# Levels of odd heads written to the other half of a bank of their own, on a kernel that runs a delta-rule recurrence beside its projections

## The chip, the cores and the metric

One core of one Trainium2 chip. The metric is the device time of one execution in microseconds (us). The kernel before takes 7672.96 us, the median of 3 runs (7669.35 to 7677.0).

## The reference, cut to what matters

An audio tower: 64 signals of 20000 samples are cut into overlapping frames and projected (MDCT) to 128 features, which gives 64 steps for each of 158 frames (padded to 160). A block of "self-referential" attention follows, then a mixture of experts. The attention has a linear part and a recurrent part:

```
q, k, rk = softmax over D=64;  beta, rbeta = sigmoid
fw_step : W += (b * (v - W k)) k^T ;  z = W q           (64 steps, starts from W = 0)
rec_step: qh = softmax(h); R += (rb * (rv - R rk)) rk^T ;  h = z + R qh
out = x + hs W_out^T
ffn: 2 shared experts + top 2 of 8 routed experts, gelu, 512 hidden
```

There are 8 heads of 64 features, and 160 x 8 independent chains (frame and head). The first system (W) is linear with known inputs, so it is solved with matrix products; so is the part of the second (R) that doesn't hang on `h`. Only `qh = softmax(h)` is truly sequential: 64 steps, one after the other.

## The kernel before, in words

**Tiles.** 80 tiles of two frames: partitions 0 to 63 hold the 64 steps of the first frame, 64 to 127 those of the second. `CHAINS` names the two halves. In each tile PE (TensorE) projects, turns keys, makes the gram matrices `K K^T` of each head (`strict_grams`, L729, and `causal_grams`, L716, both through `gram`, L707, into the three banks `ab`), raises the masked matrices to powers (`product`, L767) and so solves both triangular systems into `X`. All of these are 64x64 matrix products, each on a quarter of the array: the quarter's rows are the partitions the operands lie in, its columns the partitions of PSUM that it writes. Products of two frames (`for w in CHAINS`) stand in turn in the program.

**Which quarter a product uses.** `gram` takes its operands from the partitions of the head (even heads 0 to 63, odd heads 64 to 127), and writes to the half of the frame: all even heads first, bank `ab[1]`, then all odd heads, bank `ab[2]`. Every other small product, `make_levels` (L844) among them, reads the half of frame `w` and writes the same half `w`.

**The levels.** At the end of a tile `make_levels` makes, for each head, the state R after 32, 40, 48 and 56 steps (`LEVELS`), from `rkrow` and `X[1]`: 4 levels x 8 heads x 2 frames = 64 products, each level into one bank of the `ring` of three PSUM banks. `take_ring` makes PE wait until the bank's last user has been copied out: with ring numbers 27 to 30 for the levels, level 0 waits for an earlier temporary, level 1 for `normedT`, level 2 for the read-out, and level 3 for the copy of level 0 (same bank). ACT (ScalarE) copies each bank to `level[n]` in SBUF (`copy_level`, L1150). The next tile's first product (`turn_first`, L795) takes the bank of level 3 and waits for its copy.

**The queue of SP.** All DMAs of this phase are issued by SP (SyncE), in the order of its program. In a tile (`body`, L610): the frames of the tile after next (`load_frames`, L562), `rk`, the residual, `u`, `z`, then `keep_rk` (L579), which waits until PE has made the last level, then `store_levels` (L585), two DMAs for each level, one for each frame. Behind them stands, where a group of eight recurrence steps ends, `end_octave` (L250): it stores `h` and, in some tiles, loads the next state (`SA` or `KU`, 2 MB for each half of the chains). Then comes the next tile's `load_frames`.

**The recurrence.** 16 tiles make a "pair" of groups of 128 chains. Once the 16 tiles are stored, `load_pair` (L632) waits for all their stores, and loads the first steps (`load_steps`, L237), the states and tails. The recurrence of this pair then runs beside the next 16 tiles: products on POOL (GpSimd), sums on DVE (VectorE), exponentials and some columns on ACT. Its parts are cut into the programs of the three engines at fixed places (`recur`, `beside_tile`), so that each engine alternates between its tile's work and the recurrence, in a fixed order. The order is written in the program; nothing decides it at run time. The first 16 tiles have no recurrence beside them, and the last pair's recurrence runs beside the feed-forward phase (from 5.22 ms on), which the change does not touch.

Of the kernel before, what the change touches and what calls it, by code (L numbers as in the profile page):

```python
# [12 lines left out]
S, NF = 64, 158  # L13
# [3 lines left out]
H, D = 8, 64  # L17
# [4 lines left out]
TILES = 80  # L22
# [5 lines left out]
PT = GROUP  # L28
# [380 lines left out]
def tiles_and_recurrence(nc, recurrence, frames_d, mdct_d, wslow_d, gamma_d, beta_d, masks_d, res_d, rk_d, u_d, z_d,  # L409
# [7 lines left out]
    with ExitStack() as ctx:  # L417
# [143 lines left out]
        def _(sp):  # L561
# [23 lines left out]
            def store_levels(i):  # L585
                for n in range(len(LEVELS)):
                    sp.wait_ge(ring_read, OWN_USES * i + own(LEVEL + n) + 1)
                    sp.sem_inc(held, 1)
                    for w in range(2):
                        sp.dma_start(s_d.rearrange("n (j w) h e d -> n w j e h d", w=2)[n, w, bass.ds(i, 1), :, :, :]  # L590
                                     .rearrange("j e h d -> (j e) h d"), level[n][w * S:(w + 1) * S, :, :])\
                            .then_inc(s_out, 16)
# [39 lines left out]
            def load_pair(x):  # L632
                for s in (rk_out, u_out, z_out):
                    sp.wait_ge(s, 32 * PT * (x + 1))
                    sp.sem_inc(held, 1)
                sp.wait_ge(s_out, 32 * len(LEVELS) * PT * (x + 1))
                sp.sem_inc(held, 1)
                recurrence.load(sp, x)
# [6 lines left out]
            sp.wait_ge(s_out, 32 * len(LEVELS) * TILES)  # L645
# [3 lines left out]
        def _(pe):  # L649
# [79 lines left out]
            def strict_grams(j, system):  # L729
# [3 lines left out]
                if system == 0:  # L733
# [8 lines left out]
                    gram(1, src, src, 0)  # L742
                    gram(2, src, src, 1)
# [100 lines left out]
            def make_levels(i):  # L844
                pe.wait_ge(rkrow_in, 16 * (i + 1))
                pe.wait_ge(x_ok, 12 * i + 12)
                for n, t in enumerate(LEVELS):
                    bank = take_ring(i, LEVEL + n)
                    pe.sem_inc(held_pe, 1)
                    for h in range(H):  # L850
                        for w in range(2):
                            rows = slice(w * S, w * S + t)
                            last = pe.matmul(bank[CHAINS[w], h * D:(h + 1) * D], rkrow[rows, h * D:(h + 1) * D],
                                             X[1][rows, h, :], start=True, stop=True)
                    last.then_inc(ring_full, 1)
# [227 lines left out]
        def _(act):  # L1083
# [66 lines left out]
            def copy_level(i, n):  # L1150
                if not (isinstance(i, int) and i == 0):
                    act.wait_ge(s_out, 32 * len(LEVELS) * i)
# [705 lines left out]
```

## Time and profile before

| | |
|---|---|
| median of 3 runs | 7672.96 us |
| the profiled execution's own time | 7666.26 us |
| its span | 7664.4 us |
| tiles 0 to 15, no recurrence beside them | 0 to 894 us |
| tiles 16 to 79, four pairs of 16 | 894 to 5216 us |
| feed-forward, last recurrence beside it | 5216 to 7664 us |
| TensorE clock granted, mean | 0.885 |
| longest wait of SP in the tile phase | 1688.5 us in 76 waits for POOL's `soft` |

### The profile page before, as it was taken

To read this page: it belongs to the slowest core of one execution; us is meant where nothing else is said; L and a number is where in the kernel's file an instruction comes from. 1 tells how busy PE (TensorE), PEld (TensorE's weight loads), DVE (VectorE), ACT (ScalarE), POOL (GpSimd) and SP (SyncE) were. 2 spreads that over 40 slices of the span, in tenths; PEclk is the share of its full clock that TensorE was granted. 3 is DMA by queue.
4 is the path that set the end of the run, shared out by engine and by line. 5 is a ranking of instruction groups with operands and counts; after the bars stand their busy time and mean duration, and the time that the engine had idled before them with its cause. 6 is when DMAs were issued, how large, how long until landed. Compare 5 with 4: busy or idle time off the path is not lost. (4 is left out here: it accounts for less than half of the span.)

```text
span 7664.4 us, 270488 instructions
## 1 busy us (share of the span) xinstructions
PE 6017.9 (79%) x110960; PEld 5269.7 (69%) x110960; DVE 4309.5 (56%) x8175; ACT 4626.2 (60%) x12586; POOL 4136.6 (54%) x1564
## 2 busy tenths in 40 slices
PE   8889788787688777787876887874777766778999
PEld 6777677666676666676666776673666665667888
DVE  2222277776676776676775777764455544543222
ACT  4444466666566666666665666665776666665444
POOL 0000078887488887488884788882455444441000
PEclk9999999898899988899888998886888888888999
DMA  2222322322322222322223223213001101000000
GB/s 44 47 47 45 104 50 44 95 68 39 102 50 66 68 67 40 104 52 63 68 69 96 49 47 93 68 38 123 18 19 41 42 13 39 16 13 16 17 20 10
DMA packets 778799, 404.41 MB, mean 53 GB/s; under 512 B 687242, under 2 KB 728468, under 8 KB 772116
## 3 DMA queue, kind: packets, MB, share of 16 engines
q1 hardware_dynamic: 777620, 387.35, 21.1%
q8 instruction: 903, 14.79, 0.8%
q14 instruction: 276, 2.26, 0.1%
HBM read 188.07 MB, written 178.19 MB: 48 GB/s over the span
## 5 line engine op out<-in xcount | busy, mean ns | idle before, releaser
L317 DVE TENSOR_REDUCE sums<-prod 128x64 f32<-128x4288 f32 (+31 forms) x640 | 1950.6, 3048 | 746.7 <-issue 468.9
L1568 PE MATMUL ffn_up<-ffn_x2T,ffn_w 128*128 128x256 f32 x3200 | 888.5, 419 | 398.9 <-ACT ffn_hid L1622 396.6
L290 POOL TENSOR_TENSOR prod<-SA,expo 128x3840 f32<-128x3840 f32 x160 | 1152.6, 7204 | 0.0
L290 POOL TENSOR_TENSOR prod<-KU,expo 128x3840 f32<-128x3840 f32 x160 | 1152.3, 7202 | 0.0
L1622 ACT ACTIVATE ffn_hid<-ffn_up,ffn_b 128x256 f32<-128x256 f32 x1600 | 690.9, 472 | 613.2 <-PE ffn_up L1568 605.1
L764 PE MATMUL xps<-X,PQ 64*64 64x64 f32 x20480 | 898.5, 231 | 119.0 <-ACT PQ L1131 88.3
L1568 PEld LDWEIGHTS ffn_up<-ffn_x2T,ffn_w 128*128 128x128 f32 x3200 | 595.9, 206 | 553.9 <-ACT ffn_hid L1622 479.4
L791 PE MATMUL ring<-PQ 64*64 64x64 f32 x20480 | 899.5, 227 | 96.5 <-ACT kqT L1116 71.1
L275 POOL TENSOR_TENSOR prod<-KU,expo 128x576 f32<-128x576 f32 (+11 forms) x240 | 708.0, 2964 | 490.5 <-ACT expo L379 490.0
L1579 PEld LDWEIGHTS ffn_dn<-ffn_w,ffn_hid 128*128 128x128 f32 x6400 | 900.6, 218 | 90.9 <-ACT ffn_hid L1622 48.8
L1579 PE MATMUL ffn_dn<-ffn_w,ffn_hid 128*128 128x128 f32 x6400 | 904.5, 302 | 52.5 <-ACT ffn_hid L1622 45.6
L764 PEld LDWEIGHTS xps<-X,PQ 64*64 64x64 f32 x20480 | 786.3, 145 | 207.7 <-issue 207.0
L791 PEld LDWEIGHTS ring<-PQ 64*64 64x64 f32 x20480 | 787.0, 143 | 103.8 <-issue 103.1
L288 POOL TENSOR_TENSOR tailprod<-tailKU,expo 128x64 f32<-128x64 f32 (+7 forms) x320 | 254.9, 796 | 994.4 <-ACT expo L379 994.4
L1127 ACT COPY PQ<-ring 128x512 f32<-128x512 f32 x960 | 553.3, 583 | 384.1 <-PE ring L791 382.5
L1697 DVE SCALAR_TENSOR_TENSOR ffn_acc<-ffn_dn,ffn_cw,ffn_acc 128x128 f32<-128x128 f32 x800 | 242.4, 344 | 933.2 <-PE ffn_dn L1579 932.7
L376 ACT ACTIVATE shift<-minus_max,einv 128x1 f32<-128x1 f32 x630 | 184.7, 293 | 886.2 <-DVE minus_max L321 885.4
L787 PE MATMUL ring<-PQ 64*64 64x64 f32 x15360 | 659.2, 223 | 59.2 <-ACT PQ L1127 39.3
L1278 POOL TENSOR_TENSOR soft<-expd,rowinv 128x512 f32<-128x512 f32 x240 | 248.8, 1050 | 846.3 <-DVE rowinv L976 846.3
L1138 ACT COPY X<-xps 128x512 f32<-128x512 f32 x960 | 559.6, 585 | 163.8 <-PE xps L764 158.8
L787 PEld LDWEIGHTS ring<-PQ 64*64 64x64 f32 x15360 | 571.9, 138 | 68.9 <-issue 67.7
L281 POOL TENSOR_TENSOR prod<-KU,scores 128x512 f32<-128x512 f32 (+11 forms) x240 | 556.9, 2370 | 89.6 <-DVE scores L303 89.3
(126 smaller groups left out, 10580.8 us busy)
## 6 DMA issues: line engine op xcount, KB each, us to landing
s_scratch<-level SPq DMA_DIRECT2D x640, 128.0 KB, 2.7
SA<-s_scratch SPq DMA_DIRECT2D x20, 2048.0 KB, 14.5
KU<-s_scratch SPq DMA_DIRECT2D x20, 2048.0 KB, 9.5
rk_scratch<-soft SPq DMA_DIRECT2D x160, 128.0 KB, 2.6
rkrow<-soft SPq DMA_DIRECT2D x80, 256.0 KB, 2.4
u_scratch<-X SPq DMA_DIRECT2D x160, 128.0 KB, 2.7
z_scratch<-zrow SPq DMA_DIRECT2D x160, 128.0 KB, 2.7
h_scratch<-Z SPq DMA_DIRECT2D x80, 256.0 KB, 2.9
```

The lines of the kernel that those rows point to most:

```text
L275: eng.tensor_tensor(self.key_rows(g, n), self.KU[g][:, 0, 0:n, :], self.expo[g][:].unsqueeze(1).to_broadcast([P, n, D]), ALU.mult).then_in ...
L281: eng.tensor_tensor(self.value_columns(g, t, m, n), self.KU[g][:, 1, m:n, :], self.scores[g][:, m:n].unsqueeze(2).to_broadcast([P, n - m, ...
L290: pool.tensor_tensor(self.value_columns(g, t, m, D), self.state_of(g, t)[:, m:D, :], self.expo[g][:, m:D].unsqueeze(2).to_broadcast([P, D ...
L317: dve.tensor_reduce(self.sums[g][:, t % 2, :], self.value_columns(g, t, 0, columns(t)).rearrange("p s d -> p d s"), AX_X, ALU.add).then_in ...
L764: return pe.matmul(xps[u // 2][w, h, :], Q[u][w, n, :], rhs, start=False, stop=last, skip_group_check=True)
L787: pe.matmul(bank[w, n * S:(n + 1) * S], Q[u][w, n, :], PW[u][w, n, :], start=True, stop=True)
L791: sq = pe.matmul(bank[w, (4 + n) * S:(5 + n) * S], PW[u][w, n, :], Q[u][w, n, :], start=True, stop=True)
L1127: act.copy(PQ[u][:].rearrange("p k n c -> p (k n c)"), ring[use % 3][:]).then_inc(ring_read, 1)
L1138: act.copy(X[s][:], xps[s][:]).then_inc(x_ok, 1)
L1568: pe.matmul(up[slot][:, 0:T], w1[:, e, f * P:(f + 1) * P], x2T[par][:], start=True, stop=True)\
L1579: last = pe.matmul(dn[e % 2][:, k * IN:(k + 1) * IN], hid[e % 2][:, f, k * P:(k + 1) * P], w2[:, e, f, :], start=(f == 0), stop=(f == FC - 1))
L1622: act.activation(hid[e % 2][:, f, :], up[n % 3][:, 0:T], ACT.Gelu, bias=b1[:, n:n + 1])\
```

## The change

Two things change on PE. `make_levels` now makes two levels at a time: the even heads of both levels go to one bank, the odd heads of both to another, and the products of odd heads write to the other half of the frame's (`CHAINS[(w + odd) % 2]`), so that four products in a row use four different quarters of the array. The first system's strict grams are written in turn, two products of an even head, two of an odd one, and no longer all even heads and then all odd ones.

What a bank holds is now different: the four even heads of two levels, or the four odd heads of two levels with the frames' halves exchanged. So `store_levels` needs for each bank four DMAs where it had two: (frame) x (level), each of 64 partitions x 4 heads x 64 elements, 64 KB. The semaphore `s_out` counts 64 where it counted 32. The number of products, their sizes, ACT's copies and the bytes stored are what they were.

```diff
             def store_levels(i):
                 for n in range(len(LEVELS)):
                     sp.wait_ge(ring_read, OWN_USES * i + own(LEVEL + n) + 1)
                     sp.sem_inc(held, 1)
+                    odd = n % 2
                     for w in range(2):
-                        sp.dma_start(s_d.rearrange("n (j w) h e d -> n w j e h d", w=2)[n, w, bass.ds(i, 1), :, :, :]
-                                     .rearrange("j e h d -> (j e) h d"), level[n][w * S:(w + 1) * S, :, :])\
-                            .then_inc(s_out, 16)
+                        rows = level[n][CHAINS[(w + odd) % 2], :, :].rearrange("p (m c) d -> p m c d", m=2)
+                        for m in range(2):
+                            dst = s_d.rearrange("n (j w) (c b) e d -> n w b j e c d", w=2, b=2)[
+                                n - odd + m, w, odd, bass.ds(i, 1), :, :, :].rearrange("j e c d -> (j e) c d")
+                            sp.dma_start(dst, rows[:, m, :, :]).then_inc(s_out, 16)
...
-                    gram(1, src, src, 0)
-                    gram(2, src, src, 1)
+                    pe.sem_inc(held_pe, 1)
+                    for c in range(H // 2):
+                        for odd, slot in ((0, 1), (1, 2)):
+                            rows = slice(odd * D, odd * D + D)
+                            for w in CHAINS:
+                                last = pe.matmul(ab[slot][w, c * S:(c + 1) * S], src[rows, c, w], src[rows, c, w],
+                                                 start=True, stop=True)
+                            if c == H // 2 - 1:
+                                last.then_inc(gram_full, 1)
...
-                for n, t in enumerate(LEVELS):
-                    bank = take_ring(i, LEVEL + n)
+                for n in range(0, len(LEVELS), 2):
+                    banks = [take_ring(i, LEVEL + n + odd) for odd in range(2)]
                     pe.sem_inc(held_pe, 1)
-                    for h in range(H):
-                        for w in range(2):
-                            rows = slice(w * S, w * S + t)
-                            last = pe.matmul(bank[CHAINS[w], h * D:(h + 1) * D], rkrow[rows, h * D:(h + 1) * D],
-                                             X[1][rows, h, :], start=True, stop=True)
-                    last.then_inc(ring_full, 1)
+                    for m, t in enumerate(LEVELS[n:n + 2]):
+                        for h in range(H):
+                            odd, column = h % 2, (m * H // 2 + h // 2) * D
+                            for w in range(2):
+                                rows = slice(w * S, w * S + t)
+                                last = pe.matmul(banks[odd][CHAINS[(w + odd) % 2], column:column + D],
+                                                 rkrow[rows, h * D:(h + 1) * D], X[1][rows, h, :], start=True, stop=True)
+                            if m == 1 and h >= H - 2:
+                                last.then_inc(ring_full, 1)
```

The other hunks only change 32 to 64 where `s_out` is waited for (in `load_pair`, in `copy_level` and at the phase's end).

On PE, the levels of one tile before, with the bank's number (`ring0`) and what the first product of each group waits for:

```order
L853 MATMUL ring0<-X1,rkrow 64x64 [waits ring_read,rkrow_in,x_ok]
L853 MATMUL ring0<-X1,rkrow 64x64 x15
L853 MATMUL ring1<-X1,rkrow 64x64 [waits normedT_ok]
L853 MATMUL ring1<-X1,rkrow 64x64 x15
L853 MATMUL ring2<-X1,rkrow 64x64 [waits ring_read]
L853 MATMUL ring2<-X1,rkrow 64x64 x15
L853 MATMUL ring0<-X1,rkrow 64x64 [waits ring_read]
L853 MATMUL ring0<-X1,rkrow 64x64 x15
```

and now, from the last products of levels 0 and 1 to the first of levels 2 and 3:

```order
L865 MATMUL ring0<-X1,rkrow 64x64 x2
L865 MATMUL ring1<-X1,rkrow 64x64 x2
L865 MATMUL ring2<-X1,rkrow 64x64 [waits ring_read]
L865 MATMUL ring2<-X1,rkrow 64x64
L865 MATMUL ring0<-X1,rkrow 64x64 x2
L865 MATMUL ring2<-X1,rkrow 64x64 x2
```

One wait stood between levels 2 and 3, for the copy of level 0; it now stands ahead of both.

On SP, the stores of the first two levels of a tile before:

```order
L583 DMA rkrow<-soft 128x512 [waits ring_full]
L587 REGISTER_ALU
L590 DMA s_scratch<-level0 64x8x64 [waits ring_read]
L590 DMA s_scratch<-level0 64x8x64
L587 REGISTER_ALU
L590 ISA [waits ring_read]
L590 DMA s_scratch<-level1 64x8x64
```

and now:

```order
L583 DMA rkrow<-soft 128x512 [waits ring_full]
L587 REGISTER_ALU
L595 DMA s_scratch<-level0 64x4x64 [waits ring_read]
L595 ISA
L595 DMA s_scratch<-level0 64x4x64 x2
L595 ISA
L595 DMA s_scratch<-level0 64x4x64
L587 REGISTER_ALU
L595 ISA [waits ring_read]
L595 DMA s_scratch<-level1 64x4x64
```

Eight DMAs of 64x8x64 elements in a tile became sixteen of 64x4x64, at the same place of the queue.

## Rows read from the trace of the kernel before

**Rows 1.** The page's first part: busy time, share, instructions.
```profile
span 7664.4 us, 270488 instructions
PE 6017.9 (79%) x110960; PEld 5269.7 (69%) x110960; DVE 4309.5 (56%) x8175; ACT 4626.2 (60%) x12586; POOL 4136.6 (54%) x1564
```
**Rows 2.** Windows: busy us by engine, PE's granted clock, DMA share, GB/s.
```profile
0.00:894.20 894.20, 787.42 (x20086) 685.12 (x20086) 240.23 (x723) 406.87 (x797) 73.00 (x91) 0.95 0.25 45
894.20:1978.20 1084.00, 841.55 (x19986) 731.90 (x19987) 755.58 (x1218) 696.27 (x2106) 820.85 (x304) 0.89 0.28 68
```
**Rows 3.** Timeline of PE, tile 0: start, length, line, product, count.
```profile
80.29 0.97 PE L712 MATMUL ab<-rkT 64*64 64x64 f32 x32
...
87.47 4.09 PE L853 MATMUL ring<-X,rkrow 32*64 32x64 f32 x128
92.34 2.08 PE L801 MATMUL ring<-masks,PQ 64*64 64x64 f32 x64 [0.78 <-ACT level L1154]
```
**Rows 4.** Windows of 10 ns on PE: records in flight (x), clock.
```profile
80.48:80.49 0.01, 0.01 (x7) 1.00 0.00 0
80.70:80.71 0.01, 0.01 (x12) 1.00 0.00 0
81.00:81.01 0.01, 0.01 (x8) 1.00 0.00 0
88.00:88.01 0.01, 0.01 (x8) 1.00 0.43 77
```
**Rows 5.** Timeline of ACT, copies of the same tile's levels.
```profile
88.67 0.58 ACT L1154 COPY level<-ring 128x512 f32<-128x512 f32 x1 [2.42 <-PE ring L853]
89.74 0.58 ACT L1154 COPY level<-ring 128x512 f32<-128x512 f32 x1 [0.49 <-PE ring L853]
90.68 0.58 ACT L1154 COPY level<-ring 128x512 f32<-128x512 f32 x1 [0.35 <-PE ring L853]
91.61 0.58 ACT L1154 COPY level<-ring 128x512 f32<-128x512 f32 x1 [0.35 <-PE ring L853]
```
**Rows 6.** ACT again, end of a tile with the recurrence beside it.
```profile
1754.37 0.58 ACT L1154 COPY level<-ring 128x512 f32<-128x512 f32 x1 [4.37 <-PE ring L853]
...
1756.54 0.59 ACT L1154 COPY level<-ring 128x512 f32<-128x512 f32 x1
...
1757.99 0.58 ACT L1154 COPY level<-ring 128x512 f32<-128x512 f32 x1
1762.02 0.29 ACT L376 ACTIVATE shift<-minus_max,einv 128x1 f32<-128x1 f32 x1 [3.45 <-DVE minus_max L321]
```
**Rows 7.** Lines of SP's DMAs: issue in ns, least/median/most.
```profile
L590 SPq DMA_DIRECT2D s_scratch<-level x640: 595/603/1785, 92.3 to 5216.0; - x160
L597 SPq DMA_DIRECT2D res_scratch<-res x80: 344/366/571, 12.4 to 5058.7; - x80
L1451 SPq DMA_DIRECT2D out<-ffn_acc x80: 492/628/675, 5357.7 to 7662.2; - x80
```
**Rows 8.** Timeline of SP, last tile before the first pair.
```profile
893.58 0.54 SPq L583 DMA_DIRECT2D rkrow<-soft  x1
894.37 7.23 SPq L590 DMA_DIRECT2D s_scratch<-level  x8
903.67 0.34 SPq L241 DMA_DIRECT2D KU<-rk_scratch  x1
...
919.76 6.67 SPq L210 DMA_DIRECT2D tailKU<-u_scratch  x1
926.89 0.34 SPq L566 DMA_DIRECT2D frames<-in_frames  x1
```
**Rows 9.** Timelines of DVE and PE: what waits for those loads, first two pairs.
```profile
912.71 0.11 DVE L295 MEMSET expo<- 128x64 f32 x1 [12.14 <-DMA Z<-z_scratch]
939.67 0.79 PE L662 MATMUL ab<-mdct,frames 128*128 128x128 f32 x2 [23.30 <-DMA frames<-in_frames]
1994.88 0.11 DVE L295 MEMSET expo<- 128x64 f32 x1 [8.79 <-DMA Z<-z_scratch]
2022.30 0.79 PE L662 MATMUL ab<-mdct,frames 128*128 128x128 f32 x2 [18.77 <-DMA frames<-in_frames]
```
**Rows 10.** Timeline of SP at the end of tile 24 (states are loaded).
```profile
1491.81 6.92 SPq L590 DMA_DIRECT2D s_scratch<-level  x8
...
1504.47 0.33 SPq L566 DMA_DIRECT2D frames<-in_frames  x1
```
**Rows 11.** PE, ACT and POOL in tile 25, behind that load.
```profile
1518.45 0.79 PE L662 MATMUL ab<-mdct,frames 128*128 128x128 f32 x2 [2.79 <-DMA frames<-in_frames]
1523.33 0.58 ACT L1127 COPY PQ<-ring 128x512 f32<-128x512 f32 x1 [5.70 <-PE ring L791]
1529.99 0.29 ACT L376 ACTIVATE shift<-minus_max,einv 128x1 f32<-128x1 f32 x1 [2.17 <-DVE minus_max L321]
1530.93 0.72 POOL L288 TENSOR_TENSOR tailprod<-tailKU,expo 128x256 f32<-128x256 f32 x1 [4.48 <-ACT expo L379]
```
**Rows 12.** Waits of PE by releaser, 894 to 5216 us: total, times, longest.
```profile
PE ring L801 <- ACT level L1154: 119.5, 48, 7.1
PE ab L712 <- DVE PQ L985: 103.2, 45, 4.4
PE ab L662 <- DMA frames<-in_frames: 101.9, 13, 23.3
```
**Rows 13.** SP and PE: frames in tile 23 and in tile 76.
```profile
1370.04 0.33 SPq L566 DMA_DIRECT2D frames<-in_frames  x1
...
1378.00 0.39 PE L662 MATMUL ab<-mdct,frames 128*128 128x128 f32 x2
...
4949.21 0.37 SPq L566 DMA_DIRECT2D frames<-in_frames  x1
...
4963.60 0.49 PE L662 MATMUL ab<-mdct,frames 128*128 128x128 f32 x2 [3.21 <-DMA frames<-in_frames]
```
**Rows 14.** SP and PE in tile 17, where only steps were stored.
```profile
993.55 0.33 SPq L566 DMA_DIRECT2D frames<-in_frames  x1
1004.02 0.38 PE L662 MATMUL ab<-mdct,frames 128*128 128x128 f32 x2
```

More of the change, by code:

```diff
@@ L635, in load_pair @@
                     sp.sem_inc(held, 1)
-                sp.wait_ge(s_out, 32 * len(LEVELS) * PT * (x + 1))
+                sp.wait_ge(s_out, 64 * len(LEVELS) * PT * (x + 1))
                 sp.sem_inc(held, 1)
@@ L644, in _ @@
             sp.wait_ge(z_out, 32 * TILES)
-            sp.wait_ge(s_out, 32 * len(LEVELS) * TILES)
+            sp.wait_ge(s_out, 64 * len(LEVELS) * TILES)
             sp.wait_ge(rkrow_in, 16 * TILES)
@@ L1151, in copy_level @@
                 if not (isinstance(i, int) and i == 0):
-                    act.wait_ge(s_out, 32 * len(LEVELS) * i)
+                    act.wait_ge(s_out, 64 * len(LEVELS) * i)
                 act.wait_ge(ring_full, OWN_USES * i + own(LEVEL + n) + 1)
```

## Prediction

> **What bounds the kernel now.** I read the page's busy shares first: no engine is above 79% [rows 1], so the bound changes along the span. The windows by stage split it [rows 2]. In tiles 0 to 15 PE is busy 787 of 894 us, 49.2 of 55.9 us a tile, and everything else is slack: that stage is PE's. In a pair with the recurrence PE is busy 842 of 1084 us, POOL 821, DVE 756, ACT 696: none is full, and a tile takes 67.8 us because three in-order engines hand the recurrence on to each other with the tile's work between. There a gain counts only if it reaches that chain, and so does a loss. Next I read the waits of PE in this stretch [rows 12]: 120 us for ACT's copy of the last level, and 102 us in 13 waits for the frames, which SP loads. The second is the surprise: SP is idle most of the time, but at some places PE sits still because of where SP stands in its queue. So this change has to be priced on two engines, PE and SP.
>
> **PE, levels (removed time).** The 64 products are 128 records in 4.09 us [rows 3], less the 0.22 us of the last one's length, over 127: 30 ns each. Records are 218 ns long and 8 are in flight at a time, from two quarters of the array [rows 4]. Can four quarters run at once? The trace of before has one such place: at 80.48 only even heads' grams run and 7 records are in flight, at 80.70 odd heads' have joined them on the other two quarters and 12 are in flight, at 81.00 again 8 [rows 4]. With four quarters in steady turn I take twice the rate, 15 ns a record; the bounds are 24 ns (the mean over that stretch, 32 records in 0.97 less 0.22 us [rows 3]) and 15, since 18 (218/12) was seen while the odd heads' stream was still filling. So a pair of levels, 64 records, takes 0.97 us.
>
> The Trainium skill speaks against this: its page "TensorE: Matmul & The Clock Gate", Back-to-back issue gap, says in my words that matmuls never start less than about 25 ns apart however small they are. By that the 128 records would take 3.2 us and not 1.9. The twelve in flight above don't fit with it, and the sum goes by them; what 25 ns would do is the fourth rival below.
>
> **PE, levels (the wait added).** Before, with S the start of the levels: copies by ACT at S+1.20, 2.27, 3.21 and 4.14, next tile's first product at S+4.87 [rows 3, 5]. After: levels 0 and 1 full at 0.97 + 0.22 = S+1.2; ACT copies level 0 for 0.58 us; PE waits for it now ahead of level 2 and restarts 0.15 us after the copy's end (as 92.34 follows the copy that ended at 92.19), at S+1.95; levels 2 and 3 are full at S+3.14; two copies end at S+4.3; the next tile starts at S+4.46. So 0.95 us less PE time ahead of SP's store, but only 0.4 us at the tile's end. Behind the waiting product stands only the next tile. With the recurrence beside it ACT puts its own work between the copies (the next step starts at 1762.02 after a wait for DVE [rows 6]), and the last copy comes when that is through: there I take 0.1 us.
>
> **PE, grams.** 32 records at 15 in place of 24 to 26 ns (some of the odd ones already overlap) save 0.35 us of PE. DVE's first mask needs the even heads' grams; their last record starts after 29 of 32 at the double rate, as soon as before, so DVE gains nothing. In stage one I take 0.3 us for PE, with the recurrence beside it nothing (bounds 0 and 0.35).
>
> Gain: 16 x 0.7 = 11 us in stage one (bounds 0 and 12), 64 x 0.1 = 6 us after it (bounds -6, if copy 2 is now late, and +45 = 64 x 0.7).
>
> **SP (added time).** Sixteen DMAs in place of eight. What does an issue cost? 0.60 us for 64x8x64 elements, 0.37 us for a plain 128x128 tile, but 0.63 us for the feed-forward's output, which is 64 partitions x 2 runs of 128 elements: as many runs as the plain tile's 128, and a quarter of the level's 512 [rows 7]. So a third dimension seems to set the cost, not the amount, and I take 0.60 for 64x4x64; the bounds are 0.30 (half, by amount) and 0.63. A store of one level takes 1.7 us now (6.92 us for eight issues [rows 10], with 0.19 us between two for registers). Eight more issues, of 0.60 + 0.15, are 6.0 us a tile. The store starts when PE has made the last level (`keep_rk`'s wait), 0.95 us earlier. Net: what is queued behind it on SP is issued 5.0 us later.
>
> Who waits for that?
> (a) *Four pair starts.* SP stores the last tile's levels until 901.6, waits for them to land, loads, and DVE, idle for 12.1 us, starts the recurrence at 912.71; PE is idle for 23.3 us until the frames, issued behind all loads, land [rows 8, 9]; likewise in the second pair, 8.8 and 18.8 us. Both engines sit waiting, so the delay counts in full. It is 5.0 us for the first three; the fourth and the second have a store that already waits or stalls, so I take 19 us for all four (bounds 0 and 22). The end of the phase adds 1 us.
> (b) *Tiles in which states are loaded ahead of the frames.* In tile 25 the frames are issued at 1504.47, behind 4 MB of states, and PE waits 2.79 us for them [rows 10, 11]. Thirteen such waits in all [rows 12], four of them the pair starts; the other nine are in tiles 25 and 28 of the first pair and their like in the others, up to tile 76 [rows 13]. A third tile of each pair, as tile 23, has the frames issued 8 us ahead of PE's use and some 2 us of room left [rows 13]. That makes 12 tiles. They give PE 8 x 5.0 + 4 x 3 = 52 us of new waits. Not all reaches the recurrence: ACT stands 5.70 us at PE's copy, then POOL 4.48 us, but ACT also waits 2.17 us for DVE after that, which can be used up [rows 11]. I take half, 26 us; bounds 0 and 52.
> (c) *Elsewhere* the frames have room: in tile 17, issued at 993.55 and needed at 1004.02, with 4 us to land, 6.5 us are left against 5.0 [rows 14]. That is the tightest; cost 0.
>
> **Sum.** -11 - 6 + 19 + 1 + 26 = +29 us on the profiled execution's 7666.3 (span 7664.4 and 1.9 around it), which makes 7695; the median of the runs is 6.7 us above that execution, so 7702 us on the scale of the runs.
>
> **Rivals.**
> 1. *SP's cost isn't there, faster.* The issue goes by amount: 0.30 us for half a transfer. The store then takes 16 x 0.45 = 7.2 us where it took 6.9, starts 0.95 earlier, and neither (a) nor (b) costs anything. Left is PE's gain, 11 us, and if half of the possible 45 us passes in the pairs, 22: 7673 - 33 = 7640. For it: 0.37 against 0.60 us. Against it: the output's 0.63. It decides at about 0.44 us an issue, where the 1.9 us of delay then left cost what PE gains.
> 2. *Covered.* (b) is absorbed whole, since POOL's work is queued ahead; (a) stays: -11 - 6 + 20 = +3, 7676 us.
> 3. *Passed on in full.* ACT's order is fixed, each of the 12 tiles pays its whole wait and the pairs gain nothing: -11 + 20 + 52 = +61, 7734 us.
> 4. *The change doesn't do what it says.* A stream over four quarters never gets below the 24 ns of the grams' stretch [rows 3]. A pair of levels then is full after 1.76 us, PE restarts at S+2.49, is through at S+4.25, and the next tile starts at S+5.6, 0.7 us later than now, because of the added wait: +11 in stage one, up to 45 in the pairs (I take 15), and SP starts no earlier, so that (a), (b) and the end are a quarter larger, 57: 7673 + 11 + 15 + 57 = 7756 us. It decides from about 18 ns a record on.
>
> **How the numbers follow.** Chances: forecast 0.46 (own range 7688 to 7718), rival 1 0.15, rival 2 0.16, rival 3 0.15, rival 4 0.08. What measurement can tell from no change is 0.2%, 15 us. Slower: forecast, 3 and 4, 0.69, less a little of the forecast's lower edge and with some of rival 2's upper one: 0.68. Same: 0.17. Faster: 0.15. The range leaves out most of rival 4 and the far part of rival 1: 7645 to 7745.
>
> **What would show it.** Right: L865 with 128 records in two pieces of about 1.2 us with a gap of 0.7 us for ACT's copy, 14 to 16 records in flight; L595 x16 with a median of 0.60 us; the frames' waits of PE at pair starts 5 us longer (23.3 to 28, 18.8 to 24), DVE's at L295 likewise; waits for frames above 100 us becoming some 170. Stage one would end 11 us earlier, and each pair last 10 to 12 us longer. Wrong: an L595 of 0.3 to 0.4 us, or pairs as long as before although the frames' waits have grown.

## The result, and the profile after

The changed kernel takes 7784.99 us (median of 4 runs, 7773.42 to 7785.78) beside 7671.16 us for the kernel before (4 runs): a ratio of 1.0144, 95% interval 1.0126 to 1.0161. The forecast was 7702 us in a range of 7645 to 7745: the direction is right, and the loss, 107 us between the two profiled spans, is more than three times the 29 us forecast.

The windows of the same two stages as in [rows 2], after (busy us by engine, granted clock third from the end):

```profile
0.00:903.30 903.30, 765.13 (x20088) 661.04 (x20089) 240.09 (x723) 404.08 (x797) 73.18 (x91) 0.94 0.25 45
903.30:2013.10 1109.80, 824.25 (x19985) 714.32 (x19985) 755.68 (x1218) 695.47 (x2106) 820.88 (x304) 0.85 0.28 66
```

PE is busy less in both stages (22 and 17 us), and yet both are longer: stage one by 9.1 us, the first pair by 25.8. The granted clock fell, from 0.95 to 0.94 and from 0.89 to 0.85. From the first product of tile 16 to that of tile 79 the kernel before takes 4254.1 us, the changed one 4348.7, 94.6 more; the end adds 3.5.

**PE's part came out as worked out, in tile 0.** PE's timeline there, the counterpart of [rows 3]:

```profile
86.37 1.32 PE L865 MATMUL ring<-X,rkrow 32*64 32x64 f32 x64
88.40 1.16 PE L865 MATMUL ring<-X,rkrow 48*64 48x64 f32 x64 [0.72 <-issue]
90.81 2.08 PE L811 MATMUL ring<-masks,PQ 64*64 64x64 f32 x64 [1.24 <-ACT level L1167]
```

ACT's timeline, the copies of [rows 5]:

```profile
87.72 1.07 ACT L1167 COPY level<-ring 128x512 f32<-128x512 f32 x2 [2.56 <-PE ring L865]
89.59 1.07 ACT L1167 COPY level<-ring 128x512 f32<-128x512 f32 x2 [0.80 <-PE ring L865]
```

A window of 10 ns in the second piece, as in [rows 4]:

```profile
88.90:88.91 0.01, 0.01 (x16) 0.01 (x10) 0.00 (x0) 0.00 (x0) 0.00 (x0) 1.00 0.71 103
```

Two pieces with a gap of 0.72 us (forecast 0.7); 16 records in flight where [rows 4] had 8; (1.16 - 0.22) / 63 = 14.9 ns a record in the second piece (forecast 15) and 17.5 in the first; PE restarts at S+2.03 (forecast 1.95), and the next tile at S+4.44 (forecast 4.46; S is the start of the first level product). The Trainium skill gives a floor of about 25 ns between the starts of two matmuls (page "TensorE: Matmul & The Clock Gate", Back-to-back issue gap). Counted by record, it doesn't hold here (14.9 ns on average); counted by product, of two records each, the 29.8 ns here lie above it. No run tells which of the two the page counts.

**SP's part too.** The issue of one store over the whole run (least/median/most ns):

```profile
L595 SPq DMA_DIRECT2D s_scratch<-level x1280: 595/603/2497, 90.3 to 5321.0; - x183
```

SP's timeline at tile 23, the counterpart of [rows 13] (before, the store at 1352.12 took 6.95 us with eight DMAs):

```profile
1366.30 13.76 SPq L595 DMA_DIRECT2D s_scratch<-level  x16
...
1391.63 0.33 SPq L566 DMA_DIRECT2D frames<-in_frames  x1
```

Half the bytes, the same 603 ns [rows 7]: the time of an issue did not go by the amount. The store takes 13.76 us for 6.95, and the frames are issued 23.1 us after the tile's first product (1368.50) where it was 16.5 (after 1353.50). The Trainium skill says (page "DMA: Bandwidth & Descriptors", Issuing engines are not separate DMA queues) that the sequencer's time for an issue is usually small beside the DMA itself; here it is 0.60 us beside 2.2 us to landing, and eight more of them a tile are what the kernel loses by, as the experiments show.

**Where it is paid.** Waits of PE by releaser, 903 to 5320 us, the counterpart of [rows 12]:

```profile
PE ab L665 <- DMA frames<-in_frames: 197.3, 17, 33.9
PE ring L811 <- ACT level L1167: 164.7, 49, 7.6
PE ab L715 <- DVE PQ L998: 106.3, 45, 4.5
```

DVE's and PE's timelines at the first two pair starts, the counterpart of [rows 9]:

```profile
928.52 0.11 DVE L295 MEMSET expo<- 128x64 f32 x1 [18.93 <-DMA Z<-z_scratch]
955.83 0.79 PE L665 MATMUL ab<-mdct,frames 128*128 128x128 f32 x2 [33.87 <-DMA frames<-in_frames]
...
2061.40 0.79 PE L665 MATMUL ab<-mdct,frames 128*128 128x128 f32 x2 [24.91 <-DMA frames<-in_frames]
```

The waits for frames grew by 95 us, and so did the stretch. The wait for ACT's level copy grew by 45 us, from 119.5: that is 64 tiles by 0.7 us, the whole of what PE saves there. PE gets to the same copy sooner and waits for it, so in the pairs nothing of the levels' gain is left.

### The profile page after: what moved, and what is told of

It is laid out like the page before. It is cut to its first block and busy times, and to the rows that moved or that the text cites. A ratio compares the mean times of both kernels' runs of the same rounds, so it can differ in the third digit from the quotient of the medians.

```text
span 7771.6 us, 271959 instructions
## 1 busy us (share of the span) xinstructions
PE 5927.6 (76%) x110960; PEld 5167.5 (66%) x110960; DVE 4311.6 (55%) x8175; ACT 4622.7 (59%) x12586; POOL 4138.2 (53%) x1564
```

## Experiments

Each kernel was timed beside the kernel before on the same chip. "Pairs" is the stretch from the first product of tile 16 to that of tile 79, "stage one" from tile 0's to tile 16's, both of the profiled execution; "waits" is PE's total for frames in the pairs. Each kernel has one profiled execution. The kernel before and the same with early frames have the same program on PE and branches of 3.89 and 3.90 us (explained below), and their stage one still differs by 12 us, so a difference of a few us in these columns shows nothing by itself.

| kernel | median us | ratio, interval | stage one | pairs | waits |
|---|---|---|---|---|---|
| before | | 1 | 851.1 | 4254.1 | 101.9 |
| after | 7784.99 | 1.0144, 1.0126 to 1.0161 | 860.6 | 4348.7 | 197.3 |
| PE's part alone | 7683.25 | 1.0018, 1.0008 to 1.0028 | 860.1 | 4257.3 | 83.9 |
| stores in sixteen, alone | 7770.48 | 1.0134, 1.0117 to 1.0151 | 855.8 | 4348.3 | 221.7 |
| after, eight merged stores | 7872.64 | 1.0272, 1.0250 to 1.0294 | 861.6 | 4451.9 | 192.5 |
| after, early frames | 7612.88 | 0.9928, 0.9909 to 0.9946 | 860.9 | 4184.5 | 0 |
| before, early frames | 7581.63 | 0.9890, 0.9874 to 0.9907 | 863.0 | 4161.5 | 0 |
| PE's part, early frames | 7594.83 | 0.9909, 0.9892 to 0.9925 | 861.9 | 4188.6 | 0 |
| levels and stores, early frames | 7599.30 | 0.9916, 0.9899 to 0.9932 | 861.8 | 4176.3 | 0 |
| wait moved, alone | 7674.21 | 1.0013, 1.0002 to 1.0023 | 854.8 | 4257.5 | |
| grams in turn, alone | 7675.59 | 1.0016, 1.0006 to 1.0025 | 858.8 | 4248.1 | |
| grams in turn, one increment more | 7660.91 | 0.9995, 0.9985 to 1.0004 | 849.5 | 4250.3 | |
| before, one increment less | 7677.13 | 1.0021, 1.0011 to 1.0030 | 860.1 | 4253.5 | |
| after, two increments more | 7772.68 | 1.0118, 1.0102 to 1.0135 | 862.6 | 4355.2 | |
| the same, early frames | 7615.58 | 0.9913, 0.9894 to 0.9932 | 862.9 | 4185.7 | 0 |

### The two halves of the change, apart

**PE's part alone:** the changed kernel with `store_levels` and its counts as before.

```diff
-                        rows = level[n][CHAINS[(w + odd) % 2], :, :].rearrange("p (m c) d -> p m c d", m=2)
-                        for m in range(2):
-                            dst = s_d.rearrange("n (j w) (c b) e d -> n w b j e c d", w=2, b=2)[
-                                n - odd + m, w, odd, bass.ds(i, 1), :, :, :].rearrange("j e c d -> (j e) c d")
-                            sp.dma_start(dst, rows[:, m, :, :]).then_inc(s_out, 16)
+                        sp.dma_start(s_d.rearrange("n (j w) h e d -> n w j e h d", w=2)[n, w, bass.ds(i, 1), :, :, :]
+                                     .rearrange("j e h d -> (j e) h d"), level[n][w * S:(w + 1) * S, :, :])\
+                            .then_inc(s_out, 16)
```

> The change's two edits on TensorE, with the stores of before: eight DMAs of 64x8x64 a tile, which put half of the states in wrong places, so the output is not the reference's; the amount of work and of bytes is that of before. Theory Q (the 114 us come from SP's queue alone, passed on in full by the twelve tiles that load states): 7655 to 7675, within 15 us of before, with PE's waits for the frames at about 100 us as before. Theory T (the new wait ahead of levels 2 and 3 and denser products cost time on TensorE itself, seen as stage one ending 9 us later): 7690 to 7720. What was forecast for PE's part alone: 7655.

**Stores in sixteen, alone:** the kernel before, with each level's store cut in two.

```diff
-                        sp.dma_start(s_d.rearrange("n (j w) h e d -> n w j e h d", w=2)[n, w, bass.ds(i, 1), :, :, :]
-                                     .rearrange("j e h d -> (j e) h d"), level[n][w * S:(w + 1) * S, :, :])\
-                            .then_inc(s_out, 16)
+                        rows = level[n][w * S:(w + 1) * S, :, :]
+                        for m in range(2):
+                            dst = s_d.rearrange("n (j w) (m h) e d -> n w m j e h d", w=2, m=2)[
+                                n, w, m, bass.ds(i, 1), :, :, :].rearrange("j e h d -> (j e) h d")
+                            sp.dma_start(dst, rows[:, 4 * m:4 * m + 4, :]).then_inc(s_out, 16)
```

> TensorE as before; only each level is stored with four DMAs of 64x4x64 in place of two of 64x8x64. Theory Q: SP is 6.8 us later behind the stores of each tile, the four pair starts and the twelve tiles pass it all: 16 x 6.5 = 104 us and a little at the end, 7775 to 7790. Half passed, as forecast: 7671 + 26 (4 pair starts) + 40 = 7730 to 7740. Theory T: below 7730.

Measured: 1.0018 and 1.0134, which add up to 1.0152; the whole change is 1.0144. So nearly the whole loss is SP's. Neither time lies quite where theory Q had it. With PE's part alone, 7683.25 us is 8 above its range and 7 below theory T's: stage one is 9 us longer, as theory T had it, but the pairs only 3. With SP's part alone, 7770.48 us is 5 below theory Q's range and 40 above theory T's. With SP's part alone, its issues ahead of tile 23 take 13.75 us, as after, and the waits of PE (899 to 5320 us) are

```profile
PE ab L664 <- DMA frames<-in_frames: 221.7, 19, 32.4
PE ring L803 <- ACT level L1156: 120.0, 48, 7.1
```

The waits for frames are as long as the changed kernel's or longer; the wait for the level copy is still that of before. With PE's part alone it is the other way round (903 to 5200 us):

```profile
PE ring L808 <- ACT level L1164: 164.3, 49, 7.6
PE ab L712 <- DVE PQ L995: 109.4, 46, 4.5
PE xps L771 <- ACT PQ L1141: 92.1, 63, 4.2
PE ab L662 <- DMA frames<-in_frames: 83.9, 8, 22.2
```

The pairs are 3 us longer than before: the 45 us of PE time come back as 45 us of waiting for ACT. The waiting comes with a lower clock: in the pairs PE is granted 1.2 GHz for 1184 us with PE's part alone, and for 963 us before; with SP's part alone it is 1041.

### Fewer issues, and frames ahead of them

**Merged stores:** the changed kernel, with the scratch laid out so that the two levels of a bank lie side by side. Eight stores of 64x8x64 do again, but a load of states now reads its heads in two runs.

```diff
-    s_d = nc.dram_tensor("s_scratch", [len(LEVELS), FRAMES, H, D, D], F32, kind="Internal").ap()
+    s_d = nc.dram_tensor("s_scratch", [len(LEVELS) // 2, FRAMES, 2, H, D, D], F32, kind="Internal").ap()
...
-        return self.s_d.rearrange("n (x g b) h e d -> n g x (b h) (e d)", g=2, b=GROUP)[
-            n, g, bass.ds(x, 1), :, :].rearrange("x p f -> (x p) f")
+        return self.s_d.rearrange("n (x g b) m h e d -> n m g x b h (e d)", g=2, b=GROUP)[
+            n // 2, n % 2, g, bass.ds(x, 1), :, :, :].rearrange("x b h f -> (x b) h f")
...
```

> The changed kernel with the states' scratch laid out so that the two levels of a bank lie at one stride: eight DMAs of 64x8x64 a tile as before, and only the 20 loads of states become three-dimensional (0.4 us of issue to 0.6). Theory Q: like TensorE's edits alone, 7650 to 7680. Theory T: 7690 to 7720, like the kernel that has TensorE's edits only.

It missed: the slowest of all, 1.0272. SP stores in 7.04 us again, but the loads of states have changed (their line's time to landing; first the kernel before, then this one):

```profile
DMA to landing us min/median/max: 7.8/12.8/27.6
```

```profile
DMA to landing us min/median/max: 12.8/21.9/33.9
```

A load of 2 MB with a third dimension lands 9 us later by the median. Behind it, at tile 23, the load of `Z` holds SP for 13.23 us (8.24 in the changed kernel), so that the frames are issued 23.1 us after the tile's first product, just as in the changed kernel. In tiles 25, 28 and 41 they are issued after 12.4 to 12.9 us, as early as in the kernel before, but land after 34.6 to 38.9, where it was 26.6 to 27.4 before and 31.1 to 31.5 in the changed kernel. So the frames wait behind the states. The edit cured one item of the queue and made another worse; as a test of the issue cost it is spoilt. It does show where the time is paid: of the 103 us by which its pairs are longer than the changed kernel's, 88 lie in the four pair starts and the twelve tiles in which states are loaded.

**Early frames:** SP issues the frames of the next tile but two right behind the residual's store, ahead of `u`, `z`, the levels and the states. They have a tile's time to land, whatever the store takes.

```diff
                 if ln is not None:
-                    load_frames(ln)
...
                 if ln is not None:
                     store_res(ln)
+                    if not (isinstance(ln, int) and ln + 1 >= TILES):
+                        load_frames(ln + 1)
```

> The changed kernel, in which SP issues the next tile's load of frames right after the residual's store, ahead of u, z, the levels and the states. Theory Q: PE's waits for frames (197 us) go; the 69 us of the twelve tiles come back and some of the 20 us that these waits cost before; the four pair starts keep their 5.6 us on DVE's side: 7671 + 9 + 23 + 3 - 10 = 7680 to 7705. If the twelve tiles wait for something else behind the level stores (states, h, z), no gain: 7770 to 7785.

> The kernel before, with the frames of the next tile but two issued by SP right behind the store of the residual, ahead of the level stores and the loads of states. Theory Q (the changed kernel lost because frames stood behind the longer store on SP; what is left of that with the early frames is only the pair starts): the 111 us of PE's waits for the frames go here too, stage one stays at 851 us where the changed kernel with early frames had 861, and each pair start is some 4 to 6 us shorter than there: 7585 us, range 7575 to 7600. Theory T (four quarters do gain in the pairs, once the frames no longer hold PE up): this kernel is no faster than the changed kernel with early frames, 7613 us or more.

> PE's part of the change alone (quarters, banks, grams in turn), with the eight stores of before, and early frames; the stored levels don't lie where the recurrence reads them, so the output isn't the reference's. Against the kernel before with early frames it tells what PE's part is worth where no frames are waited for. Theory Q: it only costs, the 9 us of stage one: 7594 us, if that one is 7585. Theory T: 10 us or more faster than the kernel before with early frames, from the pairs.

The changed kernel with it is 172 us faster, twice what its theory Q forecast: 7612.88 us for 7680 to 7705. The kernel before with it is 85 us faster than without, and the fastest of all here. Its forecast of 7585 us (measured 7581.63) was right by luck in part: stage one was to stay at 851 us and took 863.0, and the pairs made up for it. The branch at the loop's end is as long as before there (3.90 us), but a tile's work ahead of the levels takes 46.75 us for 45.95, with PE at 1.2 GHz for 4.99 us of it where it was 4.10. It takes away the wait for frames, which stood first or third in the lists above; the waits of PE in this version of the kernel before (905 to 5100 us) begin

```profile
PE ring L802 <- ACT level L1155: 119.9, 48, 7.1
PE ab L713 <- DVE PQ L986: 109.1, 44, 4.4
PE xps L765 <- ACT PQ L1132: 83.8, 58, 3.9
```

The pairs are 92.6 us shorter for 101.9 us of waits removed. What the change costs once the queue doesn't matter: 0.9928 against 0.9890, 0.4%, and PE's part alone is half of that (0.9909), though these two intervals overlap. The forecast for PE's part (7594 us, measured 7594.83) was luck as well: it was to cost the 9 us of stage one and nothing else, and stage one is 1 us shorter than in the kernel before with early frames, while the pairs are 27 us longer (4188.6 against 4161.5), in steps of 2 to 4 us in some tiles. The two profiled executions are 22.6 us apart and the medians 13, so half of the 27 may be scatter. What is clear is that PE's part gains nothing in the pairs. The windows of the pairs, before and with PE's part, both with early frames (PE's granted clock third from the end):

```profile
905.88:5067.33 4161.45, 3306.52 (x78682) 2877.50 (x78683) 2963.40 (x4797) 2735.80 (x8274) 3231.96 (x1199) 0.90 0.29 69
904.49:5093.08 4188.59, 3264.59 (x78682) 2821.59 (x78683) 2965.66 (x4797) 2735.69 (x8274) 3232.18 (x1199) 0.86 0.29 69
```

PE is at 1.2 GHz for 1139 us where it was 867. Of these 272 us, 213 lie right behind the levels: between them and the next tile (109 for 30) and in the next tile's first quarter (320 for 186), which is where PE's longer wait for ACT's copy is. That this clock makes the pairs longer is likely, but no run shows it alone.

### Stage one: the branch at the loop's end

Stage one was to be 11 us shorter, and is 9 us longer with PE's part alone. Averages over its 14 tiles in the loop: from the first level product, S, to the next tile 7.74 us before and 8.04 after; from a tile's first product to S 45.95 and 46.33. In tile 0, ahead of the loop, the first of these is 4.44. What lies in the others is the branch to the loop's start on PE's sequencer (least/median/most ns, x15, of which the last isn't taken), here before and after:

```profile
L545 PEldq COMPARE_BRANCH  x15: 83/3863/4284, 140.2 to 892.8; - x15
```

```profile
L545 PEldq COMPARE_BRANCH  x15: 83/4648/5142, 138.8 to 901.7; - x15
```

It starts at S+3.46 before and at S+2.90 after, as the levels are through 0.56 us sooner, and takes 0.87 us more on average of the 14 that are taken (3.89 and 4.76), so it ends 0.3 us later. (The 3.64 us in the expectations below is the mean for the kernel before with the one that isn't taken among them; 3.89 is the number to compare.) So of the 9 us, 4 are the tile's end and 5 the work ahead of S. What is it that lengthens the branch?

**Wait moved, alone:** the kernel before, both banks taken ahead of level 2.

```diff
-                    bank = take_ring(i, LEVEL + n)
-                    pe.sem_inc(held_pe, 1)
+                    if n % 2 == 0:
+                        banks = [take_ring(i, LEVEL + n + odd) for odd in range(2)]
+                        pe.sem_inc(held_pe, 1)
+                    bank = banks[n % 2]
```

> The kernel before, only the wait for the copy of level 0 moved from level 3 to ahead of level 2, products, banks and stores as they were. Stage one of the changed kernel is 9 us longer, PE's branch back to the loop's start takes 4.76 us there where it took 3.64. Theory B1 (the branch takes longer because the products stand in another order and end earlier, so that it starts earlier): here the levels end 0.5 us later, the branch stays at 3.6 us, stage one is 851 us plus at most 0.5 us a tile. Theory B2 (the moved wait itself makes the loop's end slow): branch 4.7 us and stage one 860 to 868. Total 7671 to 7680 us by the first, 7680 to 7690 by the second.

**Grams in turn, alone:** the second hunk of the change.

> The kernel before, with only the first system's grams of even and odd heads in turn. If PE's part loses through the levels and the end of the loop, this is the time of before within 4 us, 7668 to 7675, stage one 848 to 853 us and the branch at 3.64 us. If the grams are what makes the code fetch at the loop's start slow, stage one is 858 us or more here.

Branch 4.07 us with the wait moved and 4.49 with the grams in turn, against 3.89. The moved wait came out by theory B1 (7674.21 us, stage one 854.8). The grams alone cost stage one 7.7 us, though the tile's work up to S is as long as before (45.92). But their loop has also one semaphore increment less a tile on PE than `gram` called twice. So the next two:

**Grams in turn, one increment more,** and **before, one increment less.**

```diff
+                    pe.sem_inc(held_pe, 1)
                     pe.sem_inc(held_pe, 1)
                     for c in range(H // 2):
```

```diff
                     gram(1, src, src, 0)
-                    gram(2, src, src, 1)
+                    gram(2, src, src, 1, held_up=False)
...
```

> The grams of even and odd heads in turn, as in the kernel with the grams alone (branch at the loop's end 4.5 us, stage one 858.8 us), with one more semaphore increment ahead of them on PE, so that PE's program has as many instructions as before (that kernel had one less a tile). Theory A (what lengthens the branch back is where the instructions lie in memory, one instruction less in the prologue and in the loop): the branch takes 3.9 us again, stage one 851 to 853. Theory P (the products' order): 4.5 us and 858 to 860.

> The kernel before with products in their old order, and only the second semaphore increment of the first system's strict grams left out on PE. Theory A: branch 4.5 us, stage one 857 to 860 us, total 7675 us. Theory P: branch 3.9 us, stage one 851, total 7671 us.

Both came out by theory A: branch 3.81 and 4.52 us, stage one 849.5 and 860.1. The order of the grams has nothing to do with it; leaving out this one instruction makes the branch 0.6 us longer. But it isn't the number of instructions by itself. With the wait moved, PE's program has one semaphore instruction less in the loop (56 for 57) and three less up to the first branch (128 for 131), exactly as with this one left out, and its branch takes 4.07 us, not 4.52. So it matters which instruction is gone, or the moved wait makes up for it; no run tells which. The records of the DMA queue that fetches instructions (queue 8, 16 KB at a time) show what differs. In the 3.8 us from just ahead of the branches of 408.8 us (before) and 409.8 us (one increment less), the two fetches' share of the DMA engines' time:

```profile
q8 instruction: 2, 0.03, 3.6%
```

```profile
q8 instruction: 2, 0.03, 4.5%
```

In 13 of the 14 branches of the kernel before, one fetch starts 0.1 to 0.4 us ahead of the branch (I take it for the code straight ahead, which the branch makes useless, and the second for the loop's start; the trace doesn't say what a fetch holds). The second starts 0.9 to 1.5 us after the branch and takes 0.9 to 1.6 us. In the one other branch the first fetch starts 0.2 us late, and this branch is the longest, 4.28 us. With SP's part alone, where PE's program is untouched, three of 14 first fetches are late, and these three take 4.24 us on average, the others 4.01. With one increment less the first starts 0.2 us after the branch in 11 of 14 and later in the rest, so that both run at a time, and the second takes 1.4 to 2.0 us; with the wait moved it starts 0.2 us ahead in 13 of 14. In the changed kernel the first starts 0.3 to 1.0 us after the branch, and the second takes 1.6 to 2.2.

**After, two increments more,** one ahead of the grams and one ahead of the levels, without and with early frames: as many semaphore instructions in the loop as before (57), though one less up to the first branch (130 for 131). The lines below are the second.

```diff
                     pe.sem_inc(held_pe, 1)
+                    if n == 0:
+                        pe.sem_inc(held_pe, 1)
                     for m, t in enumerate(LEVELS[n:n + 2]):
```

> The changed kernel with two more semaphore increments a tile on PE (one ahead of the grams, one ahead of the levels), so that its program has as many of them as before. Theory A (the branch's time goes by where the loop's instructions lie, and that alone turned stage one's gain into a loss): branch 3.9 us in place of 4.76, stage one 848 us (860.6 less 14 x 0.9), under the 851 of before, total 13 us less than the changed kernel: 1.0127 of before where it has 1.0144. Theory E (the levels that end earlier let the branch start at a worse moment too): branch 4.3 us or more, stage one 855 or more.

> The same with early frames. Theory A: stage one 848 to 850 us, total 0.991 of before, 13 us less than the changed kernel with early frames (0.9928), and still slower than the kernel before with early frames (0.989), since in the pairs the 8 more issues ahead of the loads remain (some 5 us each pair) and four quarters bring nothing there. If it comes out under 0.989, PE's gain of the levels counts once SP and the code's place don't take it.

Theory A fell here: branch 4.81 us, stage one 862.6. The first fetch still starts 0.5 us after the branch or later. So with the levels in four quarters the number of instructions in the loop doesn't bring the short branch back (theory E), and PE's gain at the tile's end turns into a longer branch. The earlier end isn't all of it: the branch starts 0.56 us earlier after S, but the first fetch also starts 0.3 to 0.4 us later after S than before (S+3.5 for S+3.17). What starts the fetch, and whether another place of the instructions would bring it forward again, stays open. With early frames theory A's 0.991 was met (0.9913), with stage one at 862.9 us for 848 to 850, so that hit is luck. The ratio of 1.0118, under the changed kernel's 1.0144, isn't explained by stage one, and the intervals overlap.

**Levels and stores, early frames:** without the grams' hunk.

> The changed kernel with early frames, the first system's grams as before: levels in four quarters and sixteen stores. Against the changed kernel with early frames (7613 us) it tells what the grams' order costs beside them. If the grams' order is what lengthens the branch, stage one is 853 to 855 us and the total 7605 us. If the levels do it too, stage one is 858 or more and the total 7610 to 7615. By either it stays slower than the kernel before with early frames (7582 us), through 8 more issues ahead of each pair's loads.

7599.30 us, under both ranges, stage one 861.8 and branch 4.79 us. Stage one tells nothing here, since the kernel before with early frames has 863.0. The branch does: this kernel has as many semaphore instructions on PE as the one with the wait moved (56 in the loop, 128 up to the first branch), and early frames alone leave the branch as it was (3.90), so the levels in four quarters take it from 4.07 to 4.79 us by themselves, as theory E has it. The median is 18 us above that of the kernel before with early frames, but the intervals of the two overlap (0.9899 to 0.9932 and 0.9874 to 0.9907).

## Why the prediction was right or wrong, point by point

| term | forecast | measured |
|---|---|---|
| stage one | -11 | +9.1 |
| four pair starts | +19 | +22.6 |
| 12 tiles with states ahead of the frames | +26 | +69.2 |
| other tiles of the pairs | -6 | +2.8 |
| end | +1 | +3.5 |
| sum | +29 | +107.2 |

**The step that failed is (b): "I take half".** The 12 tiles were the right ones, and so was the delay in sum: in them the product of the frames starts 54 us later in all, counted from the tile's first product (2.9 to 5.6 us each), and 52 was forecast. That the sums are so near is luck in part: the eight tiles at 5.0 gave 36 us for 40, the four like tile 23 gave 18 for 12. But the delay was passed on in full, and more. The half rested on ACT's wait of 2.17 us for DVE [rows 11], read as slack. The changed kernel's tile 23 shows what it is, on PE, on ACT and on POOL:

```profile
1397.57 0.79 PE L665 MATMUL ab<-mdct,frames 128*128 128x128 f32 x2 [3.62 <-DMA frames<-in_frames]
```

```profile
1402.44 0.59 ACT L1140 COPY PQ<-ring 128x512 f32<-128x512 f32 x1 [5.89 <-PE ring L801]
1411.15 0.29 ACT L376 ACTIVATE shift<-minus_max,einv 128x1 f32<-128x1 f32 x1 [2.83 <-DVE minus_max L321]
```

```profile
1412.09 0.86 POOL L288 TENSOR_TENSOR tailprod<-tailKU,expo 128x320 f32<-128x320 f32 x1 [6.06 <-ACT expo L379]
```

and the same step of the kernel before, with no wait of ACT for PE ahead of it:

```profile
1389.43 0.29 ACT L376 ACTIVATE shift<-minus_max,einv 128x1 f32<-128x1 f32 x1 [2.83 <-DVE minus_max L321]
```

ACT comes to this step 6.7 us late, counted from the tile's first product (42.65 us for 35.93), and still waits the same 2.83 us for DVE. In tile 25, from which the half was taken, ACT's wait of 2.17 us is 2.23 after the change, with the step 4.7 us late. DVE needs what ACT made a moment before, so its part starts late by as much. A wait inside a ring of engines that hand work to each other isn't room by itself; it is room only if it shrinks when something comes late. Rival 3 had this (passed in full, 7734 us) with a chance of 0.15.

**The bound of (b) was too low too**: the clock wasn't in it, and the rest goes with the clock. Tile 23's frames are 4.6 us late, and the tile is 6.8 us longer. The five microseconds behind the product of the frames, before and after (the granted clock is the third number from the end):

```profile
1378.00:1383.00 5.00, 5.00 (x158) 4.88 (x158) 4.74 (x11) 2.72 (x9) 5.00 (x5) 1.00 0.01 3
```

```profile
1397.50:1402.50 5.00, 4.93 (x76) 4.71 (x78) 1.06 (x4) 0.06 (x1) 5.00 (x3) 0.50 0.34 52
```

PE had stood for 3.62 us, and goes on at 1.2 GHz where it had 2.4; the window holds 76 records for 158. Of the 12 tiles, those whose clock behind the frames was 1.00 before (23, 28, 41, 55, 71) lose 3.7 to 5.2 us by the frames and 5.4 to 6.8 in all; three that had 0.50 already (25, 44, 73) lose 4.9, 4.6 and 5.6 by the frames, and 4.7, 4.8 and 5.8 in all. All 12 together lose 69.2 us for 54.

**Stage one:** the levels' 0.4 us is right in tile 0, where nothing else follows, and wrong in the 14 others: the branch, in which PE sits for 51 us already before, took it, and 4 us more in all. I had taken the end of a tile from the one tile that is ahead of the loop. The row was there to be read (waits of PE 95 to 890 us, of before and of after):

```profile
PE ring L801 <- issue: 51.1, 14, 4.0
```

```profile
PE ring L811 <- issue: 67.2, 14, 5.2
```

The grams' 0.3 us isn't there at all. The other 5 us are the 0.38 us a tile by which the work ahead of S got longer. It isn't the levels' own: with SP's part alone it is 0.31 us, and with early frames alone, PE's program untouched, 0.80. Over the 210 loop tiles of the 15 profiled executions the work ahead of S gets 0.43 us longer for each us that PE spends in it at 1.2 GHz (correlation 0.75). The time at 1.2 GHz is 4.33 us a tile after and 4.10 before, which by this makes 0.1 of the 0.38 us; the rest is not settled.

**The floor of 25 ns:** the prediction counted the Trainium skill's floor by record (see the section on the result). Since a product is two records, the two quarters of before (30 ns a record, 60 a product [rows 3]) and the four of after (29.8 a product) don't go below it if it counts products, so these rates don't decide against the page.

**Right:** the rate of four quarters, 0.60 us for the smaller DMA (rivals 1 and 4 fell by their own rows), the pair starts within 4 us, and the other tiles' room of 6.5 us. SP's delay was a little small: at tile 23 the store takes 6.8 us more (forecast 6.0) and starts 0.8 us sooner (0.95), and with 0.6 us lost in the issues behind it the frames are issued 6.6 us later, not 5.0.

## What to carry to other kernels

Price an edit also in the issues it adds to an in-order DMA queue, and look for what is queued behind them that someone soon needs; moving that load ahead of the stores was worth 85 us here, by itself. Where engines hand work to each other in a ring, as here, count on a delay being passed on whole, and look at the clock behind the new wait; take less only if a run shows the next wait shrink. A total that comes out as forecast proves little while its stages don't. Measure a tile's end in the loop, not in the prologue.

## What the runs showed of the hardware

- 64x64 float32 products over four quarters in turn are listed 14.9 ns a record apart, 16 in flight; over two quarters it was 30 ns and 8 [rows 3, 4].
- A taken loop branch on PE takes 3.9 us here, with a loop of some 1250 matmul records (half as many products). It takes 4.5 with one certain instruction less, and 4.8 with the levels in four quarters. In the short ones a first fetch of instructions starts ahead of the branch, in the long ones behind it.
- A store's issue takes 0.60 us whether it moves 64 or 128 KB, and a load of 2 MB of states with a third dimension lands after 21.9 us in place of 12.8 (medians).
- Three tiles that had PE at 2.4 GHz behind the frames' product and, after a longer wait, at 1.2 (23, 28, 55) are 6.8 us longer, for 4.3 to 5.2 us of delay.
